# Post-norm attention and mixture of experts on eight cores: query rotation in PSUM, global tokens in quarters of the array

**Trace summary.** How to read it: one execution, slowest core, us unless ns; L and a number is a source line. 1 busy time by engine, 2 the same in 40 slices (tenths; PEclk the granted TensorE clock), 3 DMA queues, 4 the chain that set the end, 5 groups by cost and what they waited for, 6 DMA issues and landing times.

```text
span 574.0 us, 10091 instructions; the slowest of 8 cores (565.1 to 574.0 us)
## 1 busy us (share of the span) xinstructions
PE 482.1 (84%) x3677; PEld 229.7 (40%) x3677; DVE 343.5 (60%) x758; ACT 310.4 (54%) x451; POOL 268.9 (47%) x273
## 2 busy tenths in 40 slices
PE   0669979998999989999999999433999999999940
PEld 0244654443444344434433344312555555555510
DVE  6197776665689874988845556792111355555562
ACT  0003317986677776777758874400222266666665
POOL 2400034667677674768746774004123355555330
PEclk9898999998999999999989999755999999999985
DMA  8699920887748582815609319956344678888674
GB/s 140 116 178 182 185 104 2 110 111 111 117 86 120 120 146 58 184 52 77 167 20 203 133 51 303 317 242 242 125 138 153 187 234 281 273 266 261 220 231 145
DMA packets 22678, 91.67 MB, mean 160 GB/s; under 512 B 3280, under 2 KB 3668, under 8 KB 20328
## 3 DMA queue, kind: packets, MB, share of 16 engines
q0 software_dynamic: 7984, 44.87, 40.5%
q1 hardware_dynamic: 12920, 39.87, 19.9%
q10 hardware_dynamic: 1728, 6.29, 3.7%
HBM read 94.45 MB, written 35.39 MB: 226 GB/s over the span
## 4 chain that ended last, share of the span: by engine, by line
PE 67%; DVE 17%; DMA 6%; ACT 5%; issue 3%; SPq 0%; POOL 0%; POOLq 0%; DVEq 0%
PE mp L973 22%; PE wb L675 10%; PE wb L742 6%; PE sp L694 6%; PE pv L708 5%; PE pv L711 3%; PE mp_t L956 3%; ACT ES L994 3%; DMA RT<-rope 3%; DVE RS L1192 3%; PE wb L731 2%; DVE QP L1189 2%; PE pv L723 2%; PE wb L668 2%; PE mp L883 2%
## 5 line engine op out<-in xcount | busy, mean ns | idle before, releaser
L589 POOL TENSOR_TENSOR ES<-ES,CB 128x256 bf16<-128x256 bf16 (+1 forms) x160 | 144.9, 920 | 137.6 <-ACT ES L994 88.9
L994 ACT ACTIVATE ES<-sp 128x1024 bf16<-128x1024 f32 (+2 forms) x160 | 143.4, 958 | 47.1 <-PE sp L694 47.0
L973 PE MATMUL mp<-EW,XGT 128*128 x624 | 142.0, 381 | 0.1
L1099 ACT CAST YB<-mp 128x1024 bf16<-128x1024 f32 x39 | 39.5, 1012 | 106.3 <-PE mp L973 101.1
L973 PEld LDWEIGHTS mp<-EW,XGT 128*128 128x128 bf16 x624 | 59.8, 98 | 65.7 <-issue 1.6
L609 POOL DMA_INDIRECT XG<-x1s,RI x39 | 37.0, 949 | 93.9 <-PE mp_t L956 53.9
L1591 DVE COPY XGT<-mp_t 128x1024 bf16<-128x1024 bf16 x39 | 27.0, 693 | 80.5 <-PE mp_t L956 74.8
L708 PE MATMUL pv<-ES,VB 128*64 128x512 bf16 (+2 forms) x448 | 68.8, 320 | 0.0
L711 PE MATMUL pv<-ES,CB 128*64 128x512 bf16 (+2 forms) x448 | 65.6, 307 | 0.0
L675 PE MATMUL wb<-XB,WQ 128*128 128x512 bf16 x256 | 60.5, 383 | 4.3 <-DVE RL L1387 3.6
L694 PE MATMUL sp<-QP,KB 64*128 64x512 bf16 (+2 forms) x448 | 55.4, 315 | 3.9 <-ACT ES L994 3.5
(11 more groups left out here) (205 smaller groups left out, 659.4 us busy)
## 6 DMA issues: line engine op xcount, KB each, us to landing
ewb<-ewt POOLq DMA_DIRECT2D x6, 2048.0 KB, 19.8
EW<-ewb SPq DMA_DIRECT2D x6, 2048.0 KB, 17.1
ys<-YB SPq DMA_DIRECT2D x39, 256.0 KB
XR<-xstd SPq DMA_DIRECT2D x16, 512.0 KB, 4.7
out<-ZA ACTq DMA_DIRECT2D x12, 512.0 KB
XB<-xfm POOLq DMA_DIRECT2D x4, 1024.0 KB, 19.8
x1s<-AT SPq DMA_DIRECT2D x16, 256.0 KB, 7.2
EW<-ewt POOLq DMA_DIRECT2D x2, 2048.0 KB, 15.7
```

The costliest lines, as they stand in the source:

```text
L589: e.tensor_tensor(v, v, m, ALU.mult).then_inc(s_mask, 1)
L973: i = e.matmul(mp[a % 2][:, 512 * half:512 * (half + 1)], XGT[a % 2][:, 128 * ci:128 * (ci + 1)], EW[:, DynSlice(v + (1024 * ci + 512 * ha ...
L994: e.activation(dst, src, AF.Exp).then_inc(s_sr[n % 2], 1)
L1099: e.copy(YB[a % 2][:], mp[a % 2][:]).then_inc(s_yr, 1)
```

**Timings so far.**

| what | value |
|---|---|
| time, median of 3 | 575.78 us (575.34 to 576.51) |
| profiled execution | 575.86 us, span 574.0 us |
| TensorE busy in 110 to 200 us | 86.11 of 90 us |
| TensorE busy in 200 to 290 us | 85.28 of 90 us |
| VectorE busy in the same two | 64.63 and 70.50 us |
| TensorE busy in 290 to 380 us | 70.00 of 90 us |
| TensorE busy in 380 to 440 us | 48.33 of 60 us |

**Computes.**

```python
# x: (8, 2048, 1024); H=16 heads, G=4 key/value heads, HD=64, WIN=256, 4 global positions
q, k, v = x @ Wq + bq, x @ Wk + bk, x @ Wv + bv
q, k = rope(q), rope(k)                       # k, v repeated for 4 heads each
mask = (|i - j| <= 256) | isg[i] | isg[j]     # isg: token is global
a = softmax(q @ k.T / 8 + where(mask, 0, -inf)) @ v
x = layernorm(x + a @ Wo + bo)
w, sel = top_k(x @ gate_w.T, 2); w = softmax(w)
x = layernorm(x + sum_k w[k] * (x @ expert_w[sel[k]].T))   # 8 experts, 1024x1024
```

**Patch.**

- Queries of quarters 1 to 3 are no longer copied to SBUF and scaled. The product with the cosine goes from PSUM to the query tile, the swap of halves and the product with the sine are done in place in PSUM, and a last addition reads PSUM. The bank is given back after that addition. The factor 0.125 moves into the exponentials.
- Global keys: masks, exponentials and zero-padded keys take 128 rows instead of 64 or 80, laid out so that `pv_globals` uses four tiles of 64 rows by 64 columns. Scores of a quarter are made in two groups of four pairs, in their own banks, at steps 5, 8, 13, 16, 21 and 24 instead of steps 7, 15 and 23. The masks need three passes instead of five.
- The addition of the output bias on GpSimd is split into two halves of 512 columns; two one-column operations take a scalar operand; in the last tiles the variance stands ahead of the next tile's first sum.

```diff
+def global_keys_at(i):
+    if i % 8 == 5 and i < 24:
+        return i // 8 + 1, 0
+    return (i // 8, 1) if i % 8 == 0 and i > 0 else None
...
         def pv_globals(i):
             c, p = i // 8, i % 8
-            e.wait_ge(s_egm, c + 1)
+            e.wait_ge(s_egm, 2 * c + p // 4 + 1)
...
+            o = 1024 * (c % 2) + 512 * (p // 4)
             for b in range(2):
                 for s in range(2):
-                    v = 128 * (2 * p + s) + 64 * (s if b == 0 else 1 - s)
-                    m = e.matmul(pv_b[b][64 * s:64 * (s + 1), 0:512], VGZ[0:80, v:v + 64],
-                                 EGM[0:80, 512 * c:512 * (c + 1)], start=False, stop=True)
+                    v = 64 * (2 * p + s)
+                    m = e.matmul(pv_b[b][64 * s:64 * (s + 1), 0:512], VGZ[64 * b:64 * (b + 1), v:v + 64],
+                                 EGM[64 * b:64 * (b + 1), o:o + 512], start=False, stop=True)
             m.then_inc(s_pv, 1)
 
-        def global_keys(c):
-            b = take(("egc", c))
-            e.wait_ge(s_q, 8 * (c + 1))
-            for p in range(8):
-                i = e.matmul(wk_b[b][0:64, 0:512], KGZ[:, 64 * p:64 * (p + 1)],
-                             QP[c][:, 512 * p:512 * (p + 1)], start=(p == 0), stop=(p == 7))
+        def global_keys(c, k):
+            b = take(("egc", c, k))
+            for p in range(4 * k, 4 * k + 4):
+                query_ready(c, p)
+                i = e.matmul(wk_b[b][:, 0:512], KGZ[:, 128 * p:128 * (p + 1)],
+                             QP[c][:, 512 * p:512 * (p + 1)], start=(p == 4 * k), stop=(p == 4 * k + 3))
             i.then_inc(s_wf[b], 1)
...
             if c < 3:
                 queries(c + 1, p)
+            if global_keys_at(i) is not None:
+                global_keys(*global_keys_at(i))
             if mid is not None:
                 project(mid, 0)
...
-            if p == 7 and c < 3:
-                global_keys(c + 1)
...
         def query_rope(c, p):
             b, turn = TURN["q", c, p]
             e.wait_ge(s_wf[b], turn + 1)
-            e.tensor_scalar(RS[:, 0:512], wk_b[b][:], CF[:, C_BQ + p:C_BQ + p + 1], 0.125,
-                            ALU.add, ALU.mult).then_inc(s_wr[b], 1)
-            e.wait_ge(s_wr[b], turn + 1)
-            rope(QP[c][:, 512 * p:512 * (p + 1)], RS[:, 0:512], c, p).then_inc(s_q, 1)
+            dst, raw = QP[c][:, 512 * p:512 * (p + 1)], wk_b[b][:]
+            step(e.scalar_tensor_tensor(dst, raw, CF[:, C_BQ + p:C_BQ + p + 1], RT[:, 1024 * c:1024 * c + 512],
+                                        ALU.add, ALU.mult))
+            e.wait_ge(s_v, cv.n)
+            step(e.stream_shuffle(raw, raw, SHUF_MASK))
+            e.wait_ge(s_v, cv.n)
+            step(e.scalar_tensor_tensor(raw, raw, CF[:, C_BS + p:C_BS + p + 1],
+                                        RT[:, 1024 * c + 512:1024 * (c + 1)], ALU.add, ALU.mult))
+            e.wait_ge(s_v, cv.n)
+            e.tensor_tensor(dst, raw, dst, ALU.add).then_inc(s_wr[b], 1)
...
-        step(e.tensor_scalar(ZR[:, :], ZR[:, :], CF[0:80, C_GP:C_GP + 1], None, ALU.subtract))
-        e.wait_ge(s_v, cv.n)
-        step(e.tensor_scalar(GCM[:, :], ZR[0:64, :], float(WIN), None, ALU.is_gt))
-        step(e.tensor_scalar(EGM[64:80, :], ZR[64:80, :], 0.0, MS[64:80, 285:286], ALU.is_equal, ALU.mult))
-        e.wait_ge(s_v, cv.n)
-        step(e.scalar_tensor_tensor(GCM[:, :], ZR[0:64, :], float(-WIN), GCM[:, :], ALU.is_lt, ALU.add))
-        e.wait_ge(s_v, cv.n)
-        step(e.tensor_scalar(GCM[:, :], GCM[:, :], MS[0:64, 285:286], None, ALU.mult))
+        step(e.tensor_scalar(ZR[:, :], ZR[:, :], CF[:, C_GP:C_GP + 1], None, ALU.subtract))
+        e.wait_ge(s_v, cv.n)
+
+        step(e.scalar_tensor_tensor(ZR[:, :], ZR[:, :], CF[:, C_SG:C_SG + 1], ZR[:, :], ALU.mult, ALU.mult))
+        e.wait_ge(s_v, cv.n)
+        step(e.tensor_scalar(GCM[:, :], ZR[:, :], CF[:, C_TH:C_TH + 1], MS[:, 285:286], ALU.is_gt, ALU.mult))
...
         for t in range(last_beside, NT):
             if t > last_beside:
                 second_choice(t)
+            variance2(t)
             if t + 1 < NT:
                 first_choice(t + 1)
-            variance2(t)
```

More of the change, by code:

```diff
@@ L48 @@
 C_IOTAC, C_BQ, C_BK, C_EPS, C_LC, C_LR, C_RM, C_RI = 0, 16, 24, 26, 27, 43, 47, 63
-C_IOTA8, C_A, C_T, C_P, C_GP, C_FREE = 67, 155, 194, 226, 227, 228
+C_IOTA8, C_A, C_T, C_P, C_GP, C_FREE, C_SG, C_TH, C_BS = 67, 155, 194, 226, 227, 228, 229, 230, 75
 CB_W = 896
@@ L192, in work_turns @@
     turn(("xpv",))
-    turn(("egc", 0))
+    for k in range(2):
+        turn(("egc", 0, k))
     for i in range(NSTEP):
@@ L198, in work_turns @@
             turn(("q", c + 1, p))
+        if global_keys_at(i) is not None:
+            turn(("egc", *global_keys_at(i)))
         if mid is not None:
@@ L208, in work_turns @@
             turn(("o", end, 0))
-        if p == 7 and c < 3:
-            turn(("egc", c + 1))
     return tab, n
@@ L232, in build_program @@
     tt_d = dram_in("ttok", [L, 256], BF16)
-    vg_d = dram_in("vgz", [80, 2048], BF16)
+    vg_d = dram_in("vgz", [128, 1024], BF16)
     bv_d = dram_in("bv", [1, 256])
@@ L288, in build_program @@
     BVB = place("BVB", [128, 256], F32, AT0 + 1024)
-    ZR = place("ZR", [80, 2048], F32, AT0 + 8192)
+    ZR = place("ZR", [128, 2048], F32, AT0 + 8192)
     G4F = place("G4F", [4, 1024], F32, AT0 + 16384)
@@ L309, in build_program @@
     LR = [place(f"LR{i}", [128, 512], F32) for i in range(2)]
-    KGZ = place("KGZ", [128, 512], BF16)
-    VGZ0 = top[0]
-    VGZ = place("VGZ", [80, 2048], BF16)
+    KGZ0 = top[0]
+    KGZ = place("KGZ", [128, 1024], BF16)
+    VGZ = place("VGZ", [128, 1024], BF16)
     EGM0 = top[0]
-    EGM = place("EGM", [80, 2048], BF16)
-    GCM = place("GCM", [64, 2048], BF16)
+    EGM = place("EGM", [128, 2048], BF16)
+    GCM = place("GCM", [128, 2048], BF16)
     assert top[0] == EGM0 + 8192
@@ L322, in build_program @@
     ZA = [place(f"ZA{i}", [128, 1024], F32, at) for i, at in enumerate((WO0, WO0 + 4096, LR0))]
-    YP = [place(f"YP{i}", [128, 1024], BF16, at) for i, at in enumerate((VGZ0, VGZ0 + 2048, RT0, RT0 + 2048))]
+    YP = [place(f"YP{i}", [128, 1024], BF16, at) for i, at in enumerate((KGZ0, KGZ0 + 2048, RT0, RT0 + 2048))]
     MM = place("MM", [128, 144], BF16)
@@ L576, in add_bo @@
             e.wait_ge(s_xr[r], 16 * (t // 2 + 1) if t < 14 else 16)
-            e.tensor_tensor(XR[r][:], XR[r][:], BOB[:], ALU.add).then_inc(s_xb, 1)
+            for half in range(2):
+                cols = slice(512 * half, 512 * (half + 1))
+                e.tensor_tensor(XR[r][:, cols], XR[r][:, cols], BOB[:, cols], ALU.add).then_inc(s_xb, 1)
         e.wait_ge(s_const, 32)
@@ L677, in queries, with query_ready @@
             i.then_inc(s_wf[b], 1)
+        def query_ready(c, p):
+            if c == 0:
+                e.wait_ge(s_q, p + 1)
+            else:
+                b, turn = TURN["q", c, p]
+                e.wait_ge(s_wr[b], turn + 1)
         def scores(i, u):
@@ L843, in tensor_program @@
         i.then_inc(s_wf[b], 1)
-        global_keys(0)
+        for k in range(2):
+            global_keys(0, k)
         for i in range(NSTEP):
@@ L993, in score_exp, with global_key_exp @@
             e.wait_ge(s_sf[n % 2], n // 2 + 1)
-            e.activation(dst, src, AF.Exp).then_inc(s_sr[n % 2], 1)
-        def global_key_exp(c):
-            b, turn = TURN["egc", c]
+            e.activation(dst, src, AF.Exp, scale=0.125).then_inc(s_sr[n % 2], 1)
+        def global_key_exp(c, k):
+            b, turn = TURN["egc", c, k]
+            o = 1024 * (c % 2) + 512 * k
             e.wait_ge(s_wf[b], turn + 1)
-            e.activation(EGM[0:64, 512 * c:512 * (c + 1)], wk_b[b][0:64, 0:512], AF.Exp).then_inc(s_wr[b], 1)
+            if c >= 2:
+                e.wait_ge(s_pv, 8 * (c - 2) + 4 * (k + 1))
+            e.activation(EGM[:, o:o + 512], wk_b[b][:], AF.Exp, scale=0.125).then_inc(s_wr[b], 1)
         def denominators(i):
@@ L1024, in rstd, with raw_rows @@
             e.activation(buf[:, st + 7:st + 8], buf[:, st + 6:st + 7], AF.Exp, scale=-0.5).then_inc(s_rstd, 1)
-        def raw_rows(n, key, bias, scale):
+        def raw_rows(n, key, bias):
             b, turn = TURN[key]
@@ L1032, in raw_rows @@
             e.activation(RS[:, 512 * (n % 2):512 * (n % 2 + 1)], wk_b[b][:], AF.Identity,
-                         bias=bias, scale=scale).then_inc(s_wr[b], 1)
+                         bias=bias).then_inc(s_wr[b], 1)
         def raw_keys(c):
@@ L1037, in raw_keys @@
                 n = 2 * c + kc + (0, 0, 4, 8)[c]
-                raw_rows(n, ("k", kc, c), CF[:, C_BK + kc:C_BK + kc + 1], 1.0)
+                raw_rows(n, ("k", kc, c), CF[:, C_BK + kc:C_BK + kc + 1])
         e.wait_ge(s_const, 32)
@@ L1042, in scalar_program @@
         raw_keys(1)
-        e.wait_ge(s_bqs, 1)
         for p in range(4):
-            raw_rows(4 + p, ("q", 0, p), BQS[:, p:p + 1], 0.125)
```

(85 more changed lines are left out.)

4 lines of the change are left out of this document (removed).

**Estimate beforehand.** TensorE was taken as the limit from step 0 of the attention on, with slack on VectorE. The terms -4 - 4.2 - 5 + 4 - 2 - 1 summed to -12.2 us, so 563.5 us, range 559 to 569.

**Outcome.** New time over old: 0.9874, so faster.

The changed kernel took 568.44 us (568.09 to 569.44), the kernel before 575.56 us beside it: ratio 0.9874, 95% interval 0.9849 to 0.9898. The forecast was 563.5 us, so 7.1 us of the 12.2 us summed up were won. The profiled execution took 568.09 us.

What follows compares the result with a forecast made beforehand.

Steps and rivals of the forecast that it cites:

- Global values in four quarters of the array: Attention steps: a pair's four global-value matmuls overlap, about 0.28 us instead of 0.43; 4 us gain counted.
- The feared 0.86 us: Slower side: the four quarters do not overlap, 0.86 us a pair, +14 us; with other projections delayed 580 us; slower 0.04.
- Wider global keys: Global-key matmuls on TensorE: at full width 32 of them cost 0.23 us instead of 0.36 each; 4.2 us gain.
- Keys moved into the steps: Quarter ends: global keys put within steps no longer wait for the last rotation; 5.0 us gain over three.
- The held bank: Steps 8 and 16: projection waits about 2 us each for the query bank, freed only after rotation; 4 us loss.
- The start: Before the attention: VectorE's masks stand on the chain with 6.9 us; two passes fewer give 2 us gain.
- The tail: Last tiles: tile 14's variance no longer waits for tile 15's rows, so normalising clears tile 15's squares; 1 us gain.

**Why the prediction was right in direction and range, and too high in its gain.**

The forecast was 563.5 us, a gain of 12.2 us; measured were 568.44 us, a gain of 7.1 us. That is 0.6 us inside the upper end of the range, 569 us. The forecast gave 0.93 to a faster kernel. It is faster, clear of the noise, but by 1.3% and not by the 2.1% of the sum.

**The main cause of the measured gain** is that TensorE waits less for VectorE in the 32 attention steps, and that the lower clock behind some of these waits went with them. This is 6.3 of the 9.1 us that the steps gave (248.5 to 239.4 us, medians of the cores); the other 2.8 are the global values in quarters of the array. It has two parts.

*Five steps with a gate product, 3.3 us, which the sum counted as nothing.* VectorE no longer stands still beside GpSimd ahead of the read-out of the gate product. In the kernel before, the first product of the rotation took 1.84 us where 0.42 is usual, and a one-column product 0.87 us instead of 0.16; the next queries waited for the read-out behind them, 0.65 us in each of five steps. With the rotation in PSUM its passes took 0.69 to 0.76 us each throughout. With the rotation, the bias addition and the variance all as before, the waits for the read-out returned, the steps took 241.0 us in place of the 236.2 with the rotation alone put back in SBUF, and the kernel took 570.1 us. The edits overlap: the PSUM rotation alone kept these steps at 8.37 us, and so did the other two edits without it.

*The ends of three quarters, 3.0 us net.* In the kernel before, a rotation pass of 0.42 us took 2.58 us beside GpSimd's bias addition of 2.60 us, and TensorE waited 2.04 us for that rotation, 5.0 us over three quarters. These waits went, 4.7 us came back as waits for a held bank, and what is left is the clock. On cores at full clock steps 8, 16 and 24 took 12.1, 12.0 and 9.4 us before (medians) and 11.8, 11.9 and 7.5 us after, 2.3 us less together, and steps 5, 13 and 21, which took up the keys, 2.3 us more. But before the change 15 of these 24 steps (three on each of eight cores) ran on at the lower clock behind their wait, at about 1.6 us each, and after it 3 of 24. Why the clock fell behind one wait and not behind another no run shows. The forecast did not reckon with it, so that the steps gave 9.1 us where 9.2 were summed is luck.

Either of two changes takes the wait at a quarter's end away. With the global keys put back there, and the rotation in PSUM, TensorE found the rotation finished 0.5 us early, and the kernel took 565.3 us. With the keys within the steps, and the rotation, the bias addition and the variance as before, that wait was gone too, though TensorE then waited for VectorE at two other places, 1.7 and 1.4 us.

The Trainium skill, SBUF — State Buffer, section "SBUF: two separate sides", says that VectorE and GpSimd lock a shared pair of ports for a whole instruction, and that a VectorE operation with two SBUF inputs needs it against a GpSimd operation that reads SBUF. The traces agree: the pass with two SBUF inputs took 2.58 us beside GpSimd's addition of 2.60 us, and passes with one input in PSUM, or with a scalar operand (0.21 us for one column), did not stretch.

**Global values in four quarters of the array: 4 us forecast, 2.8 measured.** The mechanism was right, the size too large: four matmuls went from 0.43 to 0.34 us, not to 0.28, so a step fell by 0.09 us (5.94 to 5.85), 31 times. The feared 0.86 us, with no overlap of the quarters, did not come. The price had been borrowed from scores, which fill half the array each.

**Wider global keys, 4.2 us forecast: a wrong reason.** The forecast took the 32 key products at 0.23 us instead of 0.36 because they fill the array's width. The 0.36 us of a key product before came from the clock, not from its 64 columns. After the 2.04 us of idle TensorE was granted 0.61 and 0.54 of its clock from 138 to 142 us, that is mostly its lower level of 1.2 GHz, and the four scores behind the keys also took 1.04 us instead of 0.54. Full width bought nothing by itself: at full clock eight narrow keys took 1.89 us on another core before the change, and eight wide ones 1.90 us with the keys put back at the quarter's end. What was won here belongs to the vanished wait and the clock behind it.

**Keys moved into the steps: 5 us forecast, as the waits at three quarters' ends go.** The mechanism was right, the forecast's reckoning of it beside the other edits was not. With the rotation, the bias addition and the variance as before, the steps took 241.0 us against 248.5 in the kernel before, and 4.2 of these 7.5 us lie where the keys were and now are (steps 8, 16 and 24 less what steps 5, 13 and 21 took up, without the quarters of the array). That is near the forecast, but it includes the clock behind the waits. But the rotation in PSUM takes the same wait away by itself. Beside it the move cost 1.6 us in the steps (239.4 against 237.8 with the keys at the quarter's end), because it put the keys between the queries and the projection in steps 8 and 16 and so made those two share a bank. With just these two queries copied out of the bank the steps took 234.9 us, and there the move is worth 2.9 us.

**The held bank: 4 us forecast, 4.5 measured.** The forecast had the projection of steps 8 and 16 wait about 2 us for the bank that a rotation holds. This step was right in place and, by the medians, in size. Copying just those two queries out of the bank brought steps 8 and 16 from 11.8 and 11.9 to 9.6 us and the kernel from 568.4 to 563.5 us. On the slowest core the same wait cost more, as the clock fell behind it in both steps: they took 13.4 and 13.5 us. That the copy brings the kernel to the very time of the forecast is chance.

**The start: 2 us of gain forecast, 2.1 us of loss measured on the median core.** The forecast took two passes of the masks off the chain ahead of the attention. This step failed twice. The masks did fall, from 6.9 to 5.1 us on VectorE, but they bound only two cores, both among the slowest: TensorE waited 4.1 and 3.5 us for the values behind them there, and at most 1.0 us on the six others, which waited 2.3 to 3.9 us for the next block of the input instead. Between the two slowest cores profiled, the start gave 1.1 us. And it overlooked that the key scores, now in two groups, take the bank in which the global values' products lie, with eight small VectorE reads of 0.42 us in the way where four were. With the bank emptied by one copy, step 0 started 2.7 us earlier and the kernel took 566.1 us, 2.4 us less.

**The tail: 1 us forecast for the variance placed ahead of the next tile's sum, 0.7 measured**, from the last expert product to the end, medians of the cores, one execution each. The new order of the variance was worth the forecast: with the variance's two operations as before and this order kept, the tail took 21.5 us, 1.1 us less than before the change. The forms with a scalar operand, at 0.21 us in place of 0.16 in the tail, go with the 0.3 to 0.4 us lost to that.

**Left open:** between the last attention step and the first expert product the median core took 57.4 us instead of 55.7, and the wait for the first gathered rows went from 7.8 to 8.0 us on six of the cores to 10.1 to 10.8 us on five. The six kernels with other variants of the change, nearly the same code there, had 55.4 to 56.8 us and waits of 7.5 to 10.8 us, one execution each. So it isn't shown that the change causes this loss, and what the gather meets there was not tried.

Behind 12.2 us of forecast, then, by the medians: in the steps 9.1 us were won where 9.2 were summed, in part from other causes; the start turned 2 us of gain into about 2 of loss, and 1.8 us more went ahead of the first expert product. Medians need not add up to the time, which is the slowest core's. Its 7.7 us less between the two profiled executions are 1.1 at the start, 7.9 in the steps, 0.2 in the expert products and 1.0 behind them, less 2.5 ahead of the first expert product.

**What to carry to other kernels.**

Before moving work away from a wait, ask what makes the awaited engine late: an operation that is several times longer here than elsewhere in the same trace names its neighbour on the other engine. When results stay in a PSUM bank or uses of a bank are added, walk the order of turns once for every step and for the start; a use whose turn comes two later waits for the last read of the first. When a change has several parts, ask which of them take the same wait away; their gains don't add up. And take the price of a matmul only from a stretch at full granted clock, and compare cores before a step's gain is put down to the change.

**What the runs showed of the hardware.**

- A one-column product of two SBUF tensors took 0.16 us in the tail and 0.87 us (median, up to 1.76) beside GpSimd's work; with a scalar operand 0.21 us everywhere.
- The same idle did not always lower the clock. In the kernel before, behind 2.05 us of wait at the end of step 7, the next eight matmuls had a granted clock of 0.52 to 0.74 on seven cores and 1.00 on the eighth. Behind the 2.24 us of wait in step 8 of the changed kernel the projection took 2.31 us on one core and 1.90 us on another.
- Four matmuls of 64 rows by 64 columns in four quarters, 512 columns each, took 0.34 us together, against 0.43 us for two pairs of 80 rows by 64.
